# A graph network's kernel: inverse roots of the node stage moved to GpSimd, and three more groups of the second hop counted instead of gathered

## The chip, the cores and the metric

One core of a Trainium2 chip runs the whole program. The metric is the device time of one execution in microseconds (us). The kernel before takes 2430.76 us, the median of three runs (2428.97 to 2431.25).

## The reference

There are 6250 nodes with 256 features and 100,000 edges, sorted by their destination `dst`; `src` is random. Two graph layers follow each other, each inside a residual layer norm.

```python
ei   = concat([x[src], edge_attr])                       # 256 + 64 columns
msg  = sigmoid(ei @ Wg + bg) * (relu(ei @ W1 + b1) @ W2 + b2)
out  = segment_sum(msg, dst) + x
out  = (out - mean(out)) * rsqrt(var(out) + 1e-5) * gamma + beta
x    = layernorm(x + out)                                # second inverse root
deg  = 1 + number of edges into a node;  dinv = rsqrt(deg)
h    = x
twice:  h = segment_sum(h[row] * dinv[row] * dinv[col], col)      # with a loop edge per node
y    = log_softmax(h @ Wl.T + bl)
return layernorm(x + y)
```

So each node needs three inverse square roots in the first layer: of the variance of `out`, of its degree, and of the variance of `x + out`. Each hop sums rows of its sources for each node.

## The kernel before, in words

The nodes lie in 49 blocks of 128 rows, in seven chunks of seven blocks; the edges in 196 groups of 512, four tiles of 128 each. Every engine has its own program, written out in order; semaphores tie them together.

**Setup.** TensorE multiplies x by the first weights (a table `p_table` in memory), while VectorE prepares index tables in pieces, one piece between two tiles (`preparation`), among them the codes by which edges are counted (`code_segment`). It ends with the flag `fits`: whether the edges lie as the plan assumes. All engines but GpSimd branch on it.

**Edge stage.** GpSimd gathers four tiles of `p_table` rows a group (L870, two slots). TensorE computes gate and message and scatters them to the rows of `agg` by a one-hot matrix; ScalarE and VectorE split numbers in upper and lower halves between. As edges are sorted, a chunk's sums are complete at a known group, and its **node stage** is then woven into the later groups: `node_piece` (L2005) gives VectorE 69 small pieces a chunk, spread evenly in number over the groups until the next chunk (`node_in_edges`, L2083). The pieces are statistics of seven blocks, the inverse roots, two row passes, statistics again, a root, a shift. An inverse root is `newton` (L1984): a bit trick and three Newton steps, eleven instructions on a column of 7 or 14 elements per partition, each waiting for the one before. Two roots (variance and degree) are made together, then copied to `dinv` (one piece more); the third has eleven pieces of its own. ScalarE scales the finished rows. The last chunk (6) comes after the edges, with nothing woven around it. GpSimd also adds beta to 49 blocks between its gathers (L878).

**First hop.** The first 124 groups (`DENSE`) are not gathered: for them a matrix of counts is built, block by block of destinations, and multiplied with all rows of h. A build (L1090) is a product of two one-hot tiles that VectorE makes (`make_codes`, L2123); ScalarE evacuates it into `counts` (L1535). A block takes 49 product steps. Four blocks (a *segment*) fit in `counts`; blocks that are done are kept in memory for the second hop. 20 blocks are counted, in 5 segments. The other 72 groups are gathered by GpSimd from `hop_table` (four slots of rows, L870) and scattered by TensorE (L1171); a *turn* is one such group, and the plan (`Dense.turns`) puts builds and steps between its scatters.

**Second hop.** The same with the kept counts: the last four blocks are still on chip and go first, interleaved, then 16 come back through a ring of three buffers that lies in the room of `counts`. 110 steps go ahead of the first turn (`STEPS_AHEAD`). `plan_last` (L571) gives each turn steps up to a cost of 500, less 100 for the scatter and 130 for each tile of the **last stage**: when a chunk's sums are complete, its tiles are turned, multiplied with Wl (L1185, L1195), and softmax and layer norm follow on VectorE and ScalarE; per chunk there is a finish (L2240) with two table loads of ScalarE ahead of it. Two tiles a turn are allowed once the steps are used up. The last chunk's seven tiles come after the last turn. The room of the codes is that of the last stage's buffers.

Of the kernel before, what the change touches and what calls it, by code (L numbers as in the profile page):

```python
# [20 lines left out]
DENSE = 124  # L21
BLOCKS = 4
SEGMENTS = 5
# [10 lines left out]
LAST_COST, LAST_TURN, STEPS_AHEAD, SPREAD_FROM = 130, 500, 110, 14  # L34
# [23 lines left out]
class Dense:  # L58
# [7 lines left out]
    def __init__(self, nodes, edges, blocks):  # L66
        self.tiles = DENSE * TILES
# [8 lines left out]
        for k in range(SEGMENTS):  # L76
            self.first.append(0 if k == 0 else min(u for u, (n, many, _) in enumerate(self.units)
                                                   if self.upper[n + many] >= self.span * k))
            self.last.append(max(u for u, (n, _, _) in enumerate(self.units) if self.lower[n] < self.span * (k + 1)))
# [3 lines left out]
        self.blocks = BLOCKS * SEGMENTS  # L83
        self.steps = self.blocks * blocks
        self.per_block = blocks

# [45 lines left out]
    def touches(self, e):  # L132

        n, _, width = self.unit(e)
        return min((self.upper[n] + width - self.span * self.segment(e)) // P, BLOCKS - 1)
# [6 lines left out]
    def banks_of(self, e):  # L142


        wide = self.unit(e)[2] * self.per_block > 512
        return [2 * (e % 2), 2 * (e % 2) + 1] if wide else [e % 4]
# [13 lines left out]
    def turns(self, groups):  # L160
# [3 lines left out]
        complete = [self.complete(m) for m in range(self.blocks - 2)]  # L164
        for _ in range(groups):
            can = sum(self.per_block for last in complete if last < entry) - step
            on_tensor, on_scalar = SCATTER_COST, 0
            while entry < self.entries and self.free_after(entry) * self.per_block <= step:
# [9 lines left out]
        assert entry == self.entries and step == self.steps - 2 * self.per_block  # L178
# [8 lines left out]
def gnn_kernel(nc, x, src, dst, edge_attr, W1, b1, W2, b2, Wg, bg, gamma, beta, Wl, bl, out):  # L187
# [19 lines left out]
    ND, NE, NA, NM = plan.tiles, plan.entries, plan.tile_entries, plan.blocks  # L207
# [3 lines left out]
    DR = DENSE // 2  # L211
    SPARSE = NG - DENSE
    WIDEST = max(width for _, _, width in RUNS)
    PITCH = plan.span + WIDEST
    assert DENSE % 2 == 0 and (RUN + 1) * P < 2048 and plan.first[0] == 0 and SHARED < plan.first[1]
    assert all((end - first) % many == 0 for first, end, many, _ in plan.runs)
    assert all(w * NB <= 512 or w % 2 == 0 and w * NB <= 1024 for _, _, w in RUNS)
    entry_ends, step_ends = plan.turns(SPARSE)
# [5 lines left out]
    counts_saved = nc.dram_tensor("counts_saved", (NM - BLOCKS, P, NB, P), F16, kind="Internal").ap()  # L224

    with ExitStack() as ctx:
# [38 lines left out]
        ROW = 4 * ND  # L265


        def scratch(name, k, dt=F32):
            return at(name, 75264 + k * ROW if k < 3 else 99904 + (k - 3) * ROW, [P, ND], dt)
# [81 lines left out]
        covered = sb("covered", [P, 2])  # L351
# [4 lines left out]
        low_c = sb("low_c", [P, ND])  # L356
# [3 lines left out]
        first_of_hop = sb("first_of_hop", [P, SPARSE])  # L360
        next_of_hop = sb("next_of_hop", [P, SPARSE])

# [13 lines left out]
        NODE_PIECES, OWN_ROWS = 6 * CHUNK + 27, 3  # L376
# [4 lines left out]
        guess = at("guess", NODE_AT + 544, [P, 2, CHUNK])  # L381
        term = at("term", NODE_AT + 608, [P, 2, CHUNK])
# [13 lines left out]
        node_work node_rows node_scaled counts_cleared w_l_stored final_loaded  # L396
# [64 lines left out]

        HOP_PAIRS = (2 * PAIRED - DENSE) // 2
        assert 0 < 2 * HOP_PAIRS <= SPARSE

        def add_of(turn):

            return turn // 2 if turn < 2 * HOP_PAIRS else turn - HOP_PAIRS

        def opens_bank(turn):
            return turn == 0 or add_of(turn) != add_of(turn - 1)  # L470

        def closes_bank(turn):
            return turn == SPARSE - 1 or add_of(turn) != add_of(turn + 1)

        def adds_of(turns):

            return add_of(turns - 1) + closes_bank(turns - 1) if turns else 0

        def adds_through(turns):

            return add_of(turns - 1) + 1 if turns > 0 else 0

        def bank_of_turn(k, turn):

            n = add_of(turn)
            return 6 + n % 2 if k == 0 or turn < SPREAD_FROM else (6, 7, 0, 1)[n % 4]

        def turns_added(k, turn):

            return max([add_of(t) + 1 for t in range(turn)  # L490
                        if add_of(t) < add_of(turn) and bank_of_turn(k, t) == bank_of_turn(k, turn)], default=0)
# [40 lines left out]

        def rows_until(c):
# [3 lines left out]
        MIXED = (NM - 1) // CHUNK  # L537
        MIXED_FIRST, MIXED_END, LATEST = CHUNK * MIXED, CHUNK * (MIXED + 1), CHUNK * (NC - 1)
        turn_over = [(CHUNK * c, CHUNK * (c + 1)) for c in range(MIXED)] + [(MIXED_FIRST, NM - 2)]
        turn_over += [(NM, MIXED_END + CHUNK)] + [(CHUNK * c, CHUNK * (c + 1)) for c in range(MIXED + 2, NC - 1)]  # L540
        turn_over += [(LATEST, NB - 3), (NB - 3, NB), (NM - 2, NM)]
# [3 lines left out]
        assert MIXED_FIRST < NM - 2 and NM < MIXED_END and complete[MIXED] > DENSE >= complete[MIXED - 1]  # L545
# [4 lines left out]
        KEPT_BLOCKS = NM - BLOCKS  # L550
        late_blocks = list(range(KEPT_BLOCKS, NM)) + list(range(CHUNK * MIXED, KEPT_BLOCKS)) + list(range(CHUNK * MIXED))
        assert sorted(late_blocks) == list(range(NM)) and sorted(late_rows) == list(range(NB))

        def late_step(step):


            if step < BLOCKS * NB:
                return step % BLOCKS, step // BLOCKS
            return BLOCKS + step // NB - BLOCKS, step % NB

        def late_done(steps):
            return steps // NB if steps >= BLOCKS * NB else 0

        def late_bank(i):
            return i if i < BLOCKS else 4 + i % 2
# [1886 lines left out]
```

## Time and profile before

| | us |
|---|---|
| median of three runs | 2430.76 |
| the profiled execution | 2430.64 |
| its span, first to last instruction | 2428.6 |

Busy shares of the span: TensorE (PE) 93%, its weight loads (PEld) 73%, VectorE (DVE) 82%, ScalarE (ACT) 68%, GpSimd (POOL) 60%. The stages, by the timeline: setup to about 128 us, edge stage to about 1504, the last chunk's node stage to about 1528, first hop to about 2016, second hop with the last stage to the end.

In the rows, matmuls overlap: their durations are longer than their distance, so the pace is read from starts or from counts. "idle before ... <- X" names what the engine waited for; "issue" means it waited for nothing that the profile shows. Spans on GpSimd are rough; distances of starts are better.

### The profile page before, as it was taken

The page shows a single profiled execution, that of the slowest core. Times are in us where ns is not written, and L with a number is a line of the kernel's source. Part 1 is how long each engine was busy: PE and PEld are TensorE (multiplying, and loading weights), DVE is VectorE, ACT ScalarE, POOL GpSimd, SP SyncE. Part 2 cuts the span into 40 slices and gives each one's busy share as a digit, 9 for nine tenths or more (in the row PEclk, how much of TensorE's full clock was granted, in tenths as well). Part 3 has the DMA queues.
Part 4 walks back from the last instruction along what each step waited for, and adds up shares of the span by engine and source line. Part 5 has one row for each costly group of instructions (what it writes and reads, how often), then busy time and mean ns, then how long its engine had stood idle before and what let it go on. Part 6 is the DMA issues. An engine that isn't in the chain of part 4 may idle for free. (4 is left out here: it accounts for less than half of the span.)

```text
span 2428.6 us, 47825 instructions
## 1 busy us (share of the span) xinstructions
PE 2261.5 (93%) x15564; PEld 1772.0 (73%) x15564; DVE 1992.2 (82%) x4785; ACT 1650.4 (68%) x3212; POOL 1453.5 (60%) x1427
## 2 busy tenths in 40 slices
PE   8979999999999999999999996689999999999973
PEld 4479999999999999999999985144455554555542
DVE  4869999999999989989999999998888863536664
ACT  2168888888888889898998886367777641112233
POOL 0056777777666566555555551367666754777773
PEclk9989999999999999999999998799999999999996
DMA  7366666666666666656656552345666626776652
GB/s 234 135 186 191 188 190 190 192 188 177 175 176 176 176 176 188 188 173 183 190 179 185 176 169 84 98 133 144 169 165 168 171 68 199 266 255 202 210 161 82
DMA packets 276204, 422.37 MB, mean 174 GB/s; under 512 B 127666, under 2 KB 198596, under 8 KB 273908
## 3 DMA queue, kind: packets, MB, share of 16 engines
q0 software_dynamic: 90368, 281.11, 39.2%
q1 hardware_dynamic: 170076, 116.99, 16.1%
q10 hardware_dynamic: 15512, 21.17, 2.5%
q8 instruction: 131, 2.15, 0.4%
q14 instruction: 117, 0.96, 0.1%
HBM read 354.78 MB, written 64.37 MB: 173 GB/s over the span
## 5 line engine op out<-in xcount | busy, mean ns | idle before, releaser
L870 POOL DMA_INDIRECT gathered<-p_table,src_t x784 | 817.4, 1043 | 579.4 <-issue 293.4
L870 POOL DMA_INDIRECT gathered<-hop_table,src_t x576 | 582.6, 1012 | 336.8 <-issue 156.4
L1039 PE MATMUL banks<-w_hi,hidden_hi 128*128 128x256 f32 x1568 | 461.6, 294 | 10.2 <-ACT banks L1420 9.8
L1039 PE MATMUL banks<-w_lo,hidden_hi 128*128 128x256 f32 x1568 | 442.3, 282 | 0.0
L1039 PE MATMUL banks<-w_hi,hidden_lo 128*128 128x256 f32 x1568 | 441.8, 282 | 0.0
L1535 ACT CAST counts<-banks 128x588 f32 (+4 forms) x460 | 309.5, 673 | 120.9 <-ACT counts L1535 54.6
L1903 DVE SCALAR_TENSOR_TENSOR hidden_lo<-banks,hidden_hi 128x512 fp32r<-128x512 f32 x392 | 268.5, 687 | 65.0 <-ACT hidden_hi L1406 62.4
L1039 PEld LDWEIGHTS banks<-w_hi,hidden_hi 128*128 128x128 f32 x1568 | 297.6, 190 | 19.2 <-ACT banks L1420 12.4
L1039 PEld LDWEIGHTS banks<-w_lo,hidden_hi 128*128 128x128 f32 x1568 | 298.5, 190 | 0.0
L1039 PEld LDWEIGHTS banks<-w_hi,hidden_lo 128*128 128x128 f32 x1568 | 297.8, 190 | 0.0
L1128 PE MATMUL banks<-parts,counts 128*128 128x512 f16 x980 | 292.4, 378 | 1.5 <-ACT counts L1535 1.4
L1923 DVE TENSOR_TENSOR msg_lo<-room,msg_hi 128x512 fp32r<-128x512 f32 x392 | 279.8, 714 | 8.2 <-ACT msg_hi L1413 8.1
L1413 ACT CAST msg_hi<-room 128x512 fp32r<-128x512 f32 x392 | 244.0, 622 | 57.5 <-DVE room L1915 56.9
L1915 DVE TENSOR_TENSOR room<-banks,gate 128x512 f32<-128x512 f32 x392 | 269.5, 687 | 11.6 <-issue 4.2
L1101 PE MATMUL banks<-codes,low_hot 128*128 128x294 f16 (+4 forms) x787 | 219.6, 336 | 56.3 <-DVE codes L2140 42.0
L1171 PE MATMUL banks<-gathered,hot_half 128*128 128x256 f16 x1152 | 221.3, 282 | 41.2 <-DMA gathered<-hop_table,src_t 40.9
L1406 ACT ACTIVATE hidden_hi<-banks 128x512 fp32r<-128x512 f32 x392 | 235.8, 602 | 2.4 <-PE banks L1016 2.2
L1016 PE MATMUL banks<-ident,gathered 128*128 128x128 f32 x1568 | 235.3, 272 | 0.0
L1420 ACT COPY banks<-bias_core 128x512 f32<-128x512 f32 x392 | 234.7, 599 | 0.0
L1171 PEld LDWEIGHTS banks<-gathered,hot_half 128*128 128x128 f16 x1152 | 112.5, 100 | 167.4 <-DMA gathered<-hop_table,src_t 51.8
L1016 PEld LDWEIGHTS banks<-ident,gathered 128*128 128x128 f32 x1568 | 196.4, 140 | 52.3 <-issue 0.4
L2172 DVE TENSOR_TENSOR hot_half<-wide,lo_t 128x512 f16<-128x512 f16 x144 | 98.4, 686 | 153.4 <-PE banks L1171 152.0
(222 smaller groups left out, 5088.3 us busy)
## 6 DMA issues: line engine op xcount, KB each, us to landing
ea<-in_edge_attr SPq DMA_DIRECT2D x196, 128.0 KB, 3.3
counts_saved<-counts SPq DMA_DIRECT2D x16, 1568.0 KB, 9.6
ring<-counts_saved SPq DMA_DIRECT2D x16, 1568.0 KB, 8.7
gathered<-p_table,src_t POOLq DMA_INDIRECT x784
p_table<-p_t ACTq DMA_DIRECT2D x48, 256.0 KB, 2.0
gathered<-hop_table,src_t POOLq DMA_INDIRECT x576, 3.0
hop_table<-parts SPq DMA_DIRECT2D x10, 896.0 KB
x_saved<-x_room SPq DMA_DIRECT2D x7, 896.0 KB, 6.0
```

Of the source, the lines that this page charges most:

```text
L870: pool.indirect_dma_start(out=rows[:, n % slots, j, :], out_offset=None, in_=table[:, :], in_offset=bass.IndirectOffsetOnAxis(ap=src_t[:, ...
L1016: last = nc.tensor.matmul(banks[:, k, turned_at(j)], gathered[:, s, j, columns], ident[:, :], start=False, stop=j == TILES - 1, is_transpo ...
L1039: last = nc.tensor.matmul(banks[:, 4 + half, j % 2 * H:(j % 2 + 1) * H], lhs, rhs, start=False, stop=n == len(products) - 1, skip_group_ch ...
L1128: last = nc.tensor.matmul(banks[:, 4 + m % 2, 0:H2], counts[:, b, P * (m % BLOCKS):P * (m % BLOCKS + 1)], parts[:, b, :], start=place_in = ...
L1171: last = nc.tensor.matmul(banks[:, bank_of_turn(k, turn), 0:H], hot_half[:, turn % HOT_TURNS * TILES + j, :], hop_rows[:, turn % HOP_SLOTS ...
L1406: nc.scalar.activation(hidden_hi[s][k], banks[:, k, :], ACT.Relu).then_inc(S["hidden_upper"], 1)
L1413: nc.scalar.copy(msg_of(msg_hi, s, half), msg_of(msg, s, half)).then_inc(S["msg_upper"], 1)
L1420: nc.scalar.copy(banks[:, 4 + half, :].rearrange("p (j n) -> p j n", j=2), bias_core.unsqueeze(1).to_broadcast([P, 2, H])).then_inc(S["cor ...
L1535: nc.scalar.copy(in_blocks_of(e, coming.pop(0) + shared, width - shared), product_of(e, int(shared))).then_inc(S["evac_done"], 1)
L1903: nc.vector.scalar_tensor_tensor(out=hidden_lo[s][k], in0=banks[:, k, :], scalar=0.0, in1=hidden_hi[s][k].bitcast(F32), op0=ALU.max, op1=A ...
L1915: nc.vector.tensor_tensor(msg_of(msg, s, half), banks[:, 4 + half, :].rearrange("p (j n) -> p j n", j=2), gate[s][:, 2 * half:2 * half + 2 ...
L1923: nc.vector.tensor_tensor(msg_of(msg_lo, s, half), msg_of(msg, s, half), msg_of(msg_hi, s, half).bitcast(F32), ALU.subtract).then_inc(S[f" ...
```

## The change

Roots. `newton` goes. A chunk has 46 pieces instead of 69. GpSimd computes base to the power of an exponent column of -0.5 into `deviation` and `dinv` (`make_roots`): two instructions after piece 16, one after piece 45, placed in its gather order behind a group that `roots_behind` gives; the last chunk's, and those of the fifth that fall behind the gathers, come after them. VectorE waits for them ahead of its second row pass and of the shift. Pieces 0 to 45 are spread over all but the last two groups of a chunk, the shift stands in the last. GpSimd gets a branch on `fits`, with the register load and the setting of the exponent ahead of its first gather.

Counts. The first hop counts 124 groups in 20 blocks as before. The second counts 127 groups in 21 blocks and gathers 69. Block 20 is a sixth segment; with what the added groups put into blocks 18 and 19 there are 26 more builds (entries 460 to 485), made at the start of the second hop: one before each of the steps 0, 12, 28, 36 and 44, six after 49 steps, five in each of the first three turns. They use the bank pairs 2, 3 and 4, 5. Three blocks (18, 19, 20) are multiplied from the chip, one after the other, 18 come back through the ring. 49 steps go ahead; a turn has a cost of 520. `covered`, the checks and the tables have room for both ends. By the plan, steps end in turn 61 of 69, and tiles come at turns 18 to 31 and 40 to 53 (one each) and 62 to 68 (two each); before, steps ended in turn 56 of 72 and two-tile turns were 58 to 64.

```diff
-DENSE = 124
+DENSE = (124, 127)
 BLOCKS = 4
-SEGMENTS = 5
+SEGMENTS = 6
+COUNTED = (20, 21)
+ON_CHIP = 3
-LAST_COST, LAST_TURN, STEPS_AHEAD, SPREAD_FROM = 130, 500, 110, 14
+LAST_COST, LAST_TURN, STEPS_AHEAD, SPREAD_FROM = 130, 520, 49, 15
+BUILDS_AHEAD, BUILDS_A_TURN = (0, 12, 28, 36, 44) + (49,) * 6, 5
...
-        NODE_PIECES, OWN_ROWS = 6 * CHUNK + 27, 3
+        ROOTS_AT, NODE_PIECES, OWN_ROWS = (2 * CHUNK + 2, 6 * CHUNK + 3), 6 * CHUNK + 4, 3
...
+        def piece_slots(c):
+            groups = begins[c + 1] - begins[c]
+            parts_of = ((0, groups - 2, 0, ROOTS_AT[1]), (groups - 1, groups, ROOTS_AT[1], NODE_PIECES))
...
+        def roots_behind(c, n):
+            return begins[c] + (min(i for i, end in enumerate(node_slots[c]) if end >= ROOTS_AT[n]) - 1) // 6 + 4
...
         def late_step(step):
-            if step < BLOCKS * NB:
-                return step % BLOCKS, step // BLOCKS
-            return BLOCKS + step // NB - BLOCKS, step % NB
+            return step // NB, step % NB
...
+            sp.wait_ge(S["evac_done"], NE)
             sp.wait_ge(S["w_l_stored"], 16)
...
+            def make_roots(c, n):
+                pool.wait_ge(S["node_work"], NODE_PIECES * c + ROOTS_AT[n])
+                if n == 0:
+                    wait_count(pool, S["node_rows"], CHUNK * (c - 1))
+                nc.gpsimd.tensor_tensor(deviation[:, c % 2, 0, :], squares[:, 0, :], exponent[:, :], ALU.pow).then_inc(
+                    S["roots_made"], 1)
+                if n == 0:
+                    nc.gpsimd.tensor_tensor(dinv[:, CHUNK * c:CHUNK * (c + 1)], squares[:, 1, :], exponent[:, :],
+                                            ALU.pow).then_inc(S["roots_made"], 1)
+            pool.wait_ge(S["fits_known"], 1)
+            nc.gpsimd.memset(exponent[:, :], -0.5).then_inc(S["exponent_set"], 1)
+            pool.wait_ge(S["exponent_set"], 1)
+            in_order = pool.value_load(fits[0:1, 0:1], min_val=0, max_val=1)
+            with pool.If(in_order):
+                for g in range(NG):
+                    gather_rows(g)
+                    for c in range(NC - 1):
+                        for n in range(2):
+                            if roots_behind(c, n) == g:
+                                make_roots(c, n)
...
             pool.wait_ge(S["hop_stored1"], 16 * all_turned)
-            for g in range(DENSE, NG):
-                gather(hop_table[1], hop_rows, HOP_SLOTS, DENSE, "h1_gathered", (("h1_scattered", 1),), g)
+            for g in range(DENSE[1], NG):
+                gather(hop_table[1], hop_rows, HOP_SLOTS, DENSE[1], "h1_gathered", (("h1_scattered", 1),), g)
...
                     for step in range(STEPS_AHEAD):
+                        if step in BUILDS_AHEAD:
+                            build(EARLIER + BUILDS_AHEAD.index(step))
                         multiply_late(step)
+                    for e in range(EARLIER + BUILDS_AHEAD.index(STEPS_AHEAD), late_entries[0]):
+                        build(e)
...
-                if q < 13:
-                    return newton(c, q + 2 * L, 2 * L + 2, squares[:, :, :], 2)
-                if q == 13:
-                    worked(c, 2 * L + 12)
-                    return nc.vector.tensor_copy(dinv[:, tiles], deviation[:, c % 2, 1, :])
...
                 if n == 1:
                     if j == 0:
                         dve.wait_ge(S["beta_added"], CHUNK * (c + 1))
+                        dve.wait_ge(S["roots_made"], 3 * c + 2)
...
-                if q < 12:
-                    return newton(c, q + 6 * L + 14, 6 * L + 15, squares[:, 0:1, :], 1)
-                if q == 12:
-                    worked(c, 6 * L + 25)
+                if q == 1:
+                    dve.wait_ge(S["roots_made"], 3 * c + 3)
                     return nc.vector.scalar_tensor_tensor(out=shift[:, c % 2, :], in0=moments[:, 1, :, 0],
```

## Rows read from the trace of the kernel before

**Rows 1.** By stage: length; busy us (count) of PE, PEld, DVE, ACT, POOL; clock; DMA; GB/s.

```profile
420.00:677.00 257.00, 257.00 (x2048) 246.99 (x2047) 239.61 (x417) 223.19 (x455) 191.90 (x179) 1.00 0.62 182
1058.00:1184.00 126.00, 124.98 (x982) 118.89 (x981) 117.84 (x257) 113.75 (x232) 75.44 (x73) 1.00 0.63 187
1184.00:1314.00 130.00, 127.87 (x990) 120.40 (x989) 120.22 (x262) 115.55 (x235) 74.35 (x72) 1.00 0.61 182
1314.00:1432.00 118.00, 114.10 (x871) 106.19 (x870) 112.28 (x253) 102.39 (x207) 64.13 (x65) 1.00 0.60 177
```

**Rows 2.** Chain of waits of the page, shares of the span by line.

```profile
POOL gathered L870 10%; PE banks L1128 5%; ACT counts L1535 5%; PE banks L1101 2%; PE banks L1171 2%; PE banks L1154 2%; DVE codes L2140 1%; DVE low_hot L2133 1%; DMA gathered<-hop_table,src_t 0%; ACTq L1535 0%; DVE hot_half L2172 0%; DMA hop_table<-parts 0%; PE banks L1104 0%; DVE counts L2154 0%; DVE agg L2162 0%
```

**Rows 3.** Timeline of GpSimd in the second hop; start, duration, what, idle before.

```profile
2028.35 0.95 POOL L870 DMA_INDIRECT gathered<-hop_table,src_t  x1 [42.80 <-DMA hop_table<-parts]
...
2179.77 0.95 POOL L870 DMA_INDIRECT gathered<-hop_table,src_t  x1 [0.30 <-PE banks L1171]
...
2393.81 0.95 POOL L870 DMA_INDIRECT gathered<-hop_table,src_t  x1 [0.30 <-issue]
```

**Rows 4.** Timeline of TensorE in the second hop: product steps and starts of turns.

```profile
2015.61 24.77 PE L1154 MATMUL banks<-parts,counts 128*128 128x512 f16 x114
...
2045.19 0.38 PE L1171 MATMUL banks<-gathered,hot_half 128*128 128x256 f16 x2
...
2050.16 0.38 PE L1171 MATMUL banks<-gathered,hot_half 128*128 128x256 f16 x2
...
2095.30 0.38 PE L1171 MATMUL banks<-gathered,hot_half 128*128 128x256 f16 x2
...
2099.85 0.38 PE L1171 MATMUL banks<-gathered,hot_half 128*128 128x256 f16 x2
```

**Rows 5.** Timeline of GpSimd and of VectorE at the first gather.

```profile
128.06 1.10 POOL L870 DMA_INDIRECT gathered<-p_table,src_t  x1 [98.99 <-issue]
...
127.96 0.86 DVE L1895 TENSOR_TENSOR ea_turned_sb<-banks,ea_turned_sb 64x256 fp32r<-64x256 f32 x2 [0.84 <-issue]
```

**Rows 6.** Timeline of VectorE between the edge stage and the first hop.

```profile
1504.32 0.15 DVE L1997 SCALAR_TENSOR_TENSOR term<-term,squares 128x7 f32<-128x7 f32 x1
...
1510.53 0.17 DVE L1989 TENSOR_SCALAR term<-squares 128x14 int32<-128x14 int32 x1
...
1512.90 2.85 DVE L2030 SCALAR_TENSOR_TENSOR agg<-agg,moments,gamma_all 128x256 f32<-128x256 f32 x7
```

**Rows 7.** Timeline of GpSimd and of TensorE, one gather and its use.

```profile
1329.07 0.94 POOL L870 DMA_INDIRECT gathered<-p_table,src_t  x1 [2.34 <-ACT banks L1437]
...
1340.05 0.40 PE L1013 MATMUL banks<-ea_turned_sb,w_e_hi 128*128 128x512 f32 x1
```

**Rows 8.** Groups by line, VectorE, 419 to 677 and 1314 to 1432; count | busy, mean ns.

```profile
L1923 DVE TENSOR_TENSOR msg_lo<-room,msg_hi 128x512 fp32r<-128x512 f32 x76 | 59.0, 776 | 0.6 <-ACT msg_hi L1413 0.6
...
L1923 DVE TENSOR_TENSOR msg_lo<-room,msg_hi 128x512 fp32r<-128x512 f32 x32 | 21.8, 681 | 0.1
```

**Rows 9.** Groups by line and shape, whole span: an add on GpSimd and on VectorE.

```profile
L878 POOL TENSOR_TENSOR x_room<-x_room,beta_all 128x256 f32<-128x256 f32 x49 | 48.5, 991 | 0.9
...
L2229 DVE TENSOR_TENSOR x_rows<-x_rows,logit_rows 128x256 f32<-128x256 f32 x42 | 17.5, 416 | 0.0
```

**Rows 10.** Groups by line and shape, whole span: the widest evacuations.

```profile
L1535 ACT CAST counts<-banks 128x784 f32 x40 | 34.8, 869 | 20.1 <-PE banks L1104 18.0 <-ACT counts L1535 2.1
```

**Rows 11.** DMA issues of the page: engine, count, us from issue to landing.

```profile
gathered<-hop_table,src_t POOLq DMA_INDIRECT x576, 3.0
```

**Rows 12.** Timeline of VectorE in the tail.

```profile
2401.66 0.17 DVE L2243 TENSOR_TENSOR last_less<-less_top,lse 128x7 f32<-128x7 f32 x1 [2.11 <-issue]
...
2404.03 0.48 DVE L2214 SCALAR_TENSOR_TENSOR logit_rows<-banks,dinv,bias_l 128x256 f32<-128x256 f32 x1 [0.39 <-PE banks L1195]
...
2409.08 0.45 DVE L2214 SCALAR_TENSOR_TENSOR logit_rows<-banks,dinv,bias_l 128x256 f32<-128x256 f32 x1
...
2410.53 0.45 DVE L2214 SCALAR_TENSOR_TENSOR logit_rows<-banks,dinv,bias_l 128x256 f32<-128x256 f32 x1
```

More of the change, by code:

```diff
@@ L82, in __init__, with base @@
         self.entries, self.tile_entries = self.start[-1], self.tile_start[-1]
-        self.blocks = BLOCKS * SEGMENTS
-        self.steps = self.blocks * blocks
+        self.early = min(e for e in range(self.entries) if self.unit(e)[0] == DENSE[0] * TILES)
+        self.steps = [counted * blocks for counted in COUNTED]
         self.per_block = blocks
+    def base(self, k):
+        return self.span * k
     def tiles_of_segment(self, k):
@@ L163, in turns @@
         entry_ends, step_ends = [entry], [step]
-        complete = [self.complete(m) for m in range(self.blocks - 2)]
+        complete = [self.complete(m) for m in range(COUNTED[0] - 2)]
         for _ in range(groups):
@@ L177, in turns @@
             step_ends.append(step)
-        assert entry == self.entries and step == self.steps - 2 * self.per_block
+        assert entry == self.early and step == self.steps[0] - 2 * self.per_block
         return entry_ends, step_ends
@@ L206, in gnn_kernel @@
     plan = Dense(N, E, NB)
-    ND, NE, NA, NM = plan.tiles, plan.entries, plan.tile_entries, plan.blocks
+    ND, NE, NA = plan.tiles, plan.entries, plan.tile_entries
+    EARLIER = plan.early
     SHARED = plan.shared
@@ L571, in plan_last @@
         def plan_last():
-            ends, halves = [STEPS_AHEAD], []
-            for turn in range(SPARSE):
+            ends, halves, entries = [STEPS_AHEAD], [], [EARLIER + len(BUILDS_AHEAD)]
+            for turn in range(SPARSE[1]):
                 tiles = 0
@@ L579, in plan_last @@
                     c = LAST[len(halves) // CHUNK]
-                    if turn <= complete[c] - DENSE or dense_until(c) and (turn < 1 or late_done(ends[-2]) < dense_until(c)):
+                    if turn <= complete[c] - DENSE[1] or dense_until(c) and (
+                            turn < 1 or late_done(ends[-2]) < dense_until(c)):
                         break
-                    if tiles and ends[-1] < plan.steps:
+                    if tiles and ends[-1] < plan.steps[1]:
                         break
@@ L1302, in _ @@
                     hop_anywhere(k)
-            for half in range(2 * SPARSE, last_half):
+            for half in range(2 * SPARSE[1], last_half):
                 last_stage(half)
@@ L2299, in hop @@
                     if turn and k == 1:
-                        for i in range(late_done(ends[turn - 1]), late_done(ends[turn])):
+                        for i in range(late_done(ends[turn - 1]) if turn > 1 else 0, late_done(ends[turn])):
                             add_dense(1, i)
@@ L2389, in hop_anywhere @@
                 else:
-                    for half in range(2 * SPARSE):
+                    for half in range(2 * SPARSE[1]):
                         last_stage(half)
@@ L2427, in _ @@
                 hop_anywhere(1)
-            for half in range(2 * SPARSE, last_half):
+            for half in range(2 * SPARSE[1], last_half):
                 last_stage(half)
```

408 lines of the change are left out of this document (227 added, 181 removed).

## The prediction, made before the change was run

> **What bounds the kernel now.** Read first the table by stage. From 420 to 677 us TensorE is busy the whole time and issues 2048 matmuls in 257 us, 7.97 a us: the edge stage runs at TensorE's own pace there. From 1058 on it does not: 982 matmuls in 126 us, 990 in 130, 871 in 118 [rows 1]. At 7.97 a us these would have taken 123.2, 124.2 and 109.3 us, so 2.8, 5.8 and 8.7 us are lost while chunks 2, 3 and 4 of the node stage are woven in, and VectorE is busy 94%, 92% and 95% of those stretches. VectorE sets the pace there, in part.
>
> Then the chain of waits: its largest share is the line that issues gathers [rows 2]. The timeline of GpSimd says where: in the second hop it issues 288 gathers from 2028.35 to 2393.81, one each 365.46 / 287 = 1.273 us, with 0.30 us between, and the one that had to look at TensorE (2179.77) waited no longer than the others [rows 3]. So the second hop is as long as its gathers, 5.09 us a turn of four. TensorE runs beside it: a product step takes 24.77 / 114 = 0.217 us and a turn with 19 steps 2050.16 - 2045.19 = 4.97 us, so scattering one group costs 4.97 - 19 x 0.217 = 0.85 us; a turn with 12 steps and a tile of the last stage takes 2099.85 - 2095.30 = 4.55, so a tile 1.1 [rows 4]. Turn for turn it keeps just below GpSimd's 5.09.
>
> **The change part by part**, against the profiled execution (2430.64 us, a span of 2428.6 and 2.0 around it; the median of the runs shown is 2430.76, 0.1 away).
>
> *Setup, +2.* VectorE prepares a sixth segment and two more cover columns, and the last pieces come two tiles later; GpSimd now waits for the verdict, sets the exponent, loads a register and branches ahead of its first gather, which starts at 128.06, when the tables are stored; everything after waits for that gather. VectorE needs 0.84 us for its own register load and branch [rows 5]. I take 0.9 for that, 0.5 for the exponent and its wait, 0.6 for the preparation; ends 0.5 and 5, as no row has a branch on GpSimd.
>
> *Edge stage, -11.* Per chunk 23 of 69 pieces go from VectorE. Twelve such pieces span 1510.53 to 1512.90 [rows 6], 0.198 each, so 4.55 us a chunk. Chunks 0 and 1 have nothing lost to win back (1 us at most). Chunk 2 can return most of its 2.8 (2.0), chunk 3 of its 5.8 (4.0: ScalarE's 14 rows stand in the first eight groups and hold the rest), chunk 4 all 4.6 of its 8.7, chunk 5, with ten groups in step, some 2, and chunk 1 0.4: 13.0. The pieces are also spread evenly now; before, big pieces stood close together and Newton's small ones apart. The new waits of VectorE (first roots before the second row pass) have seven pieces ahead of them, more than a group of time. GpSimd's two powers stand behind a gather: GpSimd sat idle for 2.34 us ahead of the one at 1329.07, so a short operation fits in [rows 7]. What they cost VectorE: while GpSimd adds beta, VectorE's subtraction of the message takes 776 ns, later, without such adds, 681 [rows 8]: 76 x 95 ns = 7.2 us over 38 adds of 0.99 us [rows 9], 0.19 each. 18 powers: up to 3.4, I take 2 off. Ends: -19 (all that is lost in the late stages returned) and -3 (ScalarE holds it).
>
> The Trainium skill, page "SBUF — State Buffer", section "SBUF: two separate sides", says that VectorE with two inputs from SBUF and GpSimd share a port pair: whichever starts first has it for its whole instruction, and the other is blocked. The rows agree in kind, with 0.19 us an add; by the whole length, 18 powers of 1 us would cost 18 us and this part would come out at +5.
>
> *Between edge stage and first hop, -4.3.* Here VectorE alone sets the time. Five Newton pieces of chunk 5 stand behind the last window add, from 1504.32: 5 x 0.198 = 1.0 go. For chunk 6 the twelve from 1510.53 to 1512.90 go, 2.37, and the powers run beside the next seven row passes, which need no root: hidden if the two take under the 2.85 of those passes. The eleven of the second root (2.2 us) become one power with a handover on either side and nothing beside it [rows 6]. No row shows a power. An add of 36 times the elements takes GpSimd 0.99 us against 0.416 on VectorE [rows 9]; a power costs more than an add per element but has few. Ends 0.2 and 5 us; I take 1.0, that row, plus 0.3 for the handovers: 2.2 - 1.3 = 0.9.
>
> The Trainium skill, page "GPSIMD Engine Reference", section "4. When to use GPSIMD", speaks against the move: elementwise work belongs on VectorE, GpSimd being about twice as slow for two inputs. The rows show 2.4. By that alone a power would take some 0.4 us and this part would be -4.9; the rule weighs one instruction for one, where here one stands for eleven.
>
> *First hop, 0.* The same 124 groups, builds and product steps. VectorE makes three codes more at its end and SyncE keeps two blocks more (128 x 49 x 128 x 2 bytes, 1.6 MB, each) before the table of the second hop; both come in turns in which TensorE is busy with products.
>
> *Second hop, -14.3.* Groups 124 to 126 are no longer gathered: 12 x 1.273 = 15.3 less. Added on TensorE: 49 steps (10.6 us) and 26 builds. Evacuating one of 784 columns takes ScalarE 0.87 us [rows 10], with its waits some 1.1, an estimate, and that paces them. Five stand among the first 49 steps: from 2015.6, where such steps begin [rows 4], 49 x 0.217 and 5 x 0.4 (an estimate from twice 392 columns at the pace of a step's 512) go to 2028, and six more at 1.1 end near 2035. The first group is issued by 2028.35 + 4 x 1.273 and lands 3.0 us later [rows 11], near 2036; before, the steps ahead lasted to 2015.61 + 24.77 = 2040.4, and TensorE was 4 us late. The other 15 fill three turns of some 5.3 us. From there a turn of 20 steps takes 20 x 0.217 + 0.85 = 5.19 us against GpSimd's 5.09, one with 13 steps and a tile 4.55 + 0.22 = 4.77. The plan has 15 long turns, 14 with a tile, 8 long, 14 with a tile, 7 long, then seven with two tiles: TensorE falls back 1.5 us, catches up, and stays within the four turns that the row slots allow. So GpSimd stays the bound. VectorE's codes slow GpSimd's gathers a little in the first turns: +1 (0 to 2). If the cover goes, each us that TensorE loses beyond the slots is a us of time.
>
> *Tail, +4.* Before, all tiles but the last seven were done by turn 64 of 72, and finishing the sixth chunk (2401.66) fell into VectorE's wait for the first of the seven (2404.03). Now the last two-tile turn is the last turn. A tile (1.1) stands between the last group's scatters, and VectorE's passes on the tile before it ahead of the last add (+1.5). Two tiles precede the seven on VectorE, each 2410.53 - 2409.08 = 1.45 us [rows 12], 2.9 in all; the wait of 2.4 hides most of it (+0.5). The finish comes behind the third of the seven, where nothing hides its 2 us (+2). Ends +1 and +8 (two table loads of ScalarE also move here).
>
> Sum: 2430.64 + 2 - 11 - 4.3 + 0 - 14.3 + 4 = **2407.0 us**.
>
> **Rivals.** *ScalarE or TensorE holds the late edge groups.* For it: ScalarE is busy 87 to 90% there and has row work in half of each chunk's groups; against: in the rows VectorE is the busier one. The edge part is then -2, and the time 2416.
>
> *TensorE becomes the bound of the second hop.* For it: long turns of 5.19, a build chain of three engines at the start, later loads of the counts. Against: it was 4 us late before without any harm. If builds take 1.5 instead of 1.1 us, 26 x 0.4 = 10 us come late, some return in tile turns: 8 us of the gain go, 2415.
>
> *The power is slow, and the kernel slower than before.* GpSimd is the gathering engine, with two slots: after a power the next gather is late. A gather that starts at 1329.07 is used at 1340.05 [rows 7]; less four issues (5 us) and 3 of landing that leaves 3, with the idle 2.3 some 5.3 us per chunk. With 5 us a power, two cost 10: 4.7 us of TensorE's time in each of six chunks (28), while between the stages 3 x 5 - 7.8 = 7 is added instead of 4.3 less. With the edge gain kept that is 2407 + 28 + 11 = 2446. It turns from about 4 us a power. Against: 896 elements are few.
>
> *The powers hold VectorE up for their whole length*, 18 x 1.0 instead of the 2 that I took: 2423. Against it the 0.19 us of [rows 8]. The rule on the shared ports is the Trainium skill's, above.
>
> *More is returned:* the late groups reach TensorE's pace and the tail costs 2: 2398.
>
> **How the numbers follow.** Forecast 0.58 (own range 2401 to 2412), ScalarE or TensorE in the edges 0.16, TensorE in the second hop 0.11, slow power 0.05, blocked VectorE 0.03, more 0.07. The range that holds 8 of 10 leaves out the slow power, the blocked VectorE and the far ends of the others: 2395 to 2421. A change under 0.2% (4.9 us) can't be told from none. Faster: 0.58 + 0.07 + 0.27 + part of 0.03, less a little for what I priced by far rows: 0.88. Same 0.07, slower 0.05.
>
> **What would show it.** Edge groups of chunk 4 at 7.1 us instead of 118 / 16 = 7.38; the powers beside the row pass of chunk 6, and the first build some 4 us earlier against the last window add; 276 gathers at 1.27 us with no wait for TensorE; some 39 us from the last gather to the end where it was 2428.6 - 2393.8 = 34.8. I am wrong if two powers take over 2.85 us, if GpSimd waits for scatters in the second hop, or if TensorE's pace in the late groups does not rise.

## The result, and the profile after

The changed kernel takes 2411.38 us (median of 4 runs, 2410.79 to 2413.97) against 2430.81 of the kernel before: ratio 0.9924, 95% interval 0.9911 to 0.9936, 19.4 us faster. Forecast were 2407.0, in 2395 to 2421. The profiled execution took 2410.93, with a span of 2409.1. Cut at the same events in both traces, in us:

| from | to | before | after | difference | forecast |
|---|---|---|---|---|---|
| start | first gather | 128.06 | 130.62 | +2.6 | +2 |
| first gather | last window add of the edges | 1375.87 | 1360.47 | -15.4 | -11 |
| that add | first build of the first hop | 24.57 | 21.24 | -3.3 | -4.3 |
| first build | first gather of the second hop | 499.85 | 497.78 | -2.1 | 0 |
| first gather | last gather | 365.46 | 354.67 | -10.8 | -14.3 |
| last gather | end | 34.79 | 44.32 | +9.5 | +4 |

So the second hop's shorter list gave 10.8 us and the end took 9.5 back. The edge stage, by windows of the changed kernel (length; busy us and count of PE, PEld, DVE, ACT, POOL; clock; DMA; GB/s), answers to [rows 1]:

```profile
420.00:677.00 257.00, 257.00 (x2043) 246.58 (x2042) 240.70 (x417) 223.20 (x456) 183.39 (x179) 1.00 0.63 183
1058.00:1184.00 126.00, 125.98 (x1002) 120.87 (x1002) 118.27 (x240) 116.59 (x237) 82.22 (x79) 1.00 0.64 189
1184.00:1314.00 130.00, 130.00 (x1033) 124.68 (x1032) 122.57 (x249) 120.48 (x246) 83.97 (x80) 1.00 0.64 189
1314.00:1432.00 118.00, 116.13 (x899) 109.31 (x898) 114.23 (x238) 106.02 (x215) 70.22 (x70) 1.00 0.61 181
```

At 7.97 matmuls a us, 0.3, 0.4 and 5.2 us are lost in the three late windows, where it was 2.8, 5.8 and 8.7. Yet VectorE is as busy as before: 118.27, 122.57 and 114.23 us against 117.84, 120.22 and 112.28. It does more of the groups' work in the same time; it was not left with more idle time.

The timeline of GpSimd at its first gather answers to [rows 5]; the branch and register load stand between its two lines:

```profile
128.80 0.10 POOL L959 MEMSET exponent<- 128x7 f32 x1 [99.72 <-DMA p_table<-p_t]
130.62 1.11 POOL L926 DMA_INDIRECT gathered<-p_table,src_t  x1 [1.72 <-issue]
```

Between the stages, timelines of VectorE and of GpSimd, for [rows 6]:

```profile
1496.65 2.85 DVE L2112 SCALAR_TENSOR_TENSOR agg<-agg,moments,gamma_all 128x256 f32<-128x256 f32 x7
1500.14 2.07 DVE L2120 SCALAR_TENSOR_TENSOR x_room<-agg,deviation,x_room 128x256 f32<-128x256 f32 x5 [0.64 <-issue]
...
1507.56 0.17 DVE L2134 SCALAR_TENSOR_TENSOR shift<-moments,deviation 128x7 f32<-128x7 f32 x1 [1.59 <-POOL deviation L952]
```

```profile
1496.82 1.65 POOL L952 TENSOR_TENSOR deviation<-squares,exponent 128x7 f32<-128x7 f32 x1 [8.37 <-DVE squares L2107]
1498.45 1.60 POOL L955 TENSOR_TENSOR dinv<-squares,exponent 128x7 f32<-128x7 f32 x1
1506.05 1.48 POOL L952 TENSOR_TENSOR deviation<-squares,exponent 128x7 f32<-128x7 f32 x1 [6.00 <-DVE squares L2131]
```

A power takes 1.48 to 1.65 us here, 1.48 to 2.0 in the whole trace. Two take 3.23 together, more than the 2.85 of the seven row passes beside them, so VectorE waits 0.64; for the third it waits 1.59. The seven passes take 2.85 us beside the powers as they did without [rows 6]: VectorE is not held up. The Trainium skill, page "SBUF — State Buffer", section "SBUF: two separate sides", has VectorE and GpSimd exclude each other for a whole instruction where VectorE has two operands in SBUF; the measurement here differs, and it decides.

The second hop, timeline of GpSimd, for [rows 3], and of VectorE beside it:

```profile
2010.11 0.95 POOL L926 DMA_INDIRECT gathered<-hop_table,src_t  x1 [42.67 <-DMA hop_table<-parts]
...
2078.45 1.14 POOL L926 DMA_INDIRECT gathered<-hop_table,src_t  x1 [0.30 <-issue]
2079.89 0.95 POOL L926 DMA_INDIRECT gathered<-hop_table,src_t  x1 [0.30 <-issue]
2081.14 0.95 POOL L926 DMA_INDIRECT gathered<-hop_table,src_t  x1 [0.30 <-issue]
2082.39 0.95 POOL L926 DMA_INDIRECT gathered<-hop_table,src_t  x1 [0.30 <-issue]
2083.64 1.14 POOL L926 DMA_INDIRECT gathered<-hop_table,src_t  x1 [0.30 <-issue]
...
2364.78 0.94 POOL L926 DMA_INDIRECT gathered<-hop_table,src_t  x1 [0.30 <-issue]
```

```profile
2078.07 0.69 DVE L2252 TENSOR_TENSOR hot_half<-wide,lo_t 128x512 f16<-128x512 f16 x1 [4.50 <-PE banks L1262]
...
2083.26 0.69 DVE L2252 TENSOR_TENSOR hot_half<-wide,lo_t 128x512 f16<-128x512 f16 x1 [3.46 <-PE banks L1262]
```

GpSimd never waits for TensorE, as forecast, but a gather comes each 354.67 / 275 = 1.290 us, not 1.273. In the lines shown one gather of the turn takes 1.14 instead of 0.95: the one into whose first 0.31 us VectorE's one-hot tile reaches. That tile is released by TensorE's scatters, so it comes once in TensorE's long turn of 5.19 us, and GpSimd's turn of four is 5.19 as well, with the same offset of 0.38 us, for nine turns in a row from 2072.00. Of 68 turns of GpSimd 30 take 5.14 to 5.21 us; in the kernel before it is 3 of 71, and most take 5.0. These 30 hold about half of the 10.9 us by which the gathers lie above 1.25 us each; the rest stands in the first turns, where VectorE makes codes beside them, and in single long issues.

The tail, timeline of VectorE, for [rows 12]:

```profile
2372.34 0.48 DVE L2268 SCALAR_TENSOR_TENSOR agg<-banks,first_of_hop,agg 128x256 f32 x1 [0.72 <-issue]
...
2375.83 0.48 DVE L2295 SCALAR_TENSOR_TENSOR logit_rows<-banks,dinv,bias_l 128x256 f32<-128x256 f32 x1 [2.62 <-ACT expo L1647]
...
2385.62 0.13 DVE L2324 TENSOR_TENSOR last_less<-less_top,lse 128x7 f32<-128x7 f32 x1
...
2393.91 0.48 DVE L2295 SCALAR_TENSOR_TENSOR logit_rows<-banks,dinv,bias_l 128x256 f32<-128x256 f32 x1 [1.17 <-PE banks L1288]
```

From the first line (the last add) to the last tile's start it is 21.6 us. In the kernel before it was 14.7:

```profile
2398.68 0.48 DVE L2188 SCALAR_TENSOR_TENSOR agg<-banks,first_of_hop,agg 128x256 f32 x1 [4.11 <-PE banks L1171]
...
2413.42 0.45 DVE L2214 SCALAR_TENSOR_TENSOR logit_rows<-banks,dinv,bias_l 128x256 f32<-128x256 f32 x1
```

### The profile page after: what moved, and what is told of

Read it like the earlier page. It is cut to its first block and busy times, and to the rows that moved or that the text cites. A ratio compares the mean times of both kernels' runs of the same rounds, so it can differ in the third digit from the quotient of the medians.

```text
span 2409.1 us, 48070 instructions
## 1 busy us (share of the span) xinstructions
PE 2263.9 (94%) x15666; PEld 1775.6 (74%) x15666; DVE 1993.6 (83%) x4691; ACT 1671.3 (69%) x3238; POOL 1472.3 (61%) x1437
## 5 line engine op out<-in xcount | busy, mean ns | idle before, releaser
L1634 ACT CAST counts<-banks 128x588 f32 (+4 forms) x486 | 331.4, 682 | 129.8 <-ACT counts L1634 58.6
L1192 PE MATMUL banks<-codes,low_hot 128*128 128x294 f16 (+4 forms) x839 | 232.4, 335 | 54.9 <-DVE codes L2220 37.3
L1262 PE MATMUL banks<-gathered,hot_half 128*128 128x256 f16 x1128 | 213.5, 274 | 22.5 <-DMA gathered<-hop_table,src_t 22.5
L1495 ACT CAST ea_turned_sb<-banks 64x256 fp32r<-64x256 f32 x392 | 144.5, 369 | 121.2 <-PE banks L1091 116.0
L1245 PE MATMUL banks<-parts,ring 128*128 128x512 f16 x882 | 226.1, 379 | 0.0
```

The costliest lines, as they stand in the source:

```text
L1192: last = nc.tensor.matmul(banks[:, bank, 0:each], low[:, :], code[:, each * n:each * (n + 1)], start=opens, stop=closes and (n > 0 or not ...
L1262: last = nc.tensor.matmul(banks[:, bank_of_turn(k, turn), 0:H], hot_half[:, turn % HOT_TURNS * TILES + j, :], hop_rows[:, turn % HOP_SLOTS ...
L1634: nc.scalar.copy(in_blocks_of(e, coming.pop(0) + shared, width - shared), product_of(e, int(shared))).then_inc(S["evac_done"], 1)
```

## The experiments

Stages as above, in us, each from one profiled execution; times are medians of five runs or more (four of e7), ratios to the kernel before on the same chip.

| kernel | time | ratio, interval | first gather | edges | between | gathers | last gather to end |
|---|---|---|---|---|---|---|---|
| e1 roots alone | 2412.70 | 0.9931, 0.9917 to 0.9944 | 130.88 | 1360.07 | 21.23 | 366.63 | 34.35 |
| e2 counts alone | 2430.92 | 1.0004, 0.9995 to 1.0013 | 129.25 | 1378.67 | 24.62 | 354.85 | 44.88 |
| e3 Newton, new places | 2429.11 | 0.9997, 0.9988 to 1.0006 | 127.97 | 1376.37 | 23.65 | 365.81 | 34.93 |
| e4 two waits moved | 2411.07 | 0.9922, 0.9908 to 0.9936 | 128.77 | 1361.73 | 20.51 | 355.11 | 47.65 |
| e5 small steps put back | 2413.46 | 0.9937, 0.9923 to 0.9950 | 128.75 | 1362.86 | 21.36 | 365.18 | 34.66 |
| e6 powers twice | 2426.81 | 0.9993, 0.9984 to 1.0002 | 130.55 | 1376.35 | 21.22 | 367.07 | 34.26 |
| e7 other order of the tail | 2398.76 | 0.9873, 0.9858 to 0.9889 | 128.46 | 1359.88 | 20.51 | 354.43 | 35.03 |
| e8 shorter turns | 2393.05 | 0.9852, 0.9838 to 0.9865 | 127.23 | 1360.58 | 20.51 | 347.90 | 35.20 |
| e9 Newton, by time | 2421.50 | 0.9964, 0.9950 to 0.9977 | 128.08 | 1368.51 | 24.77 | 366.07 | 34.45 |
| e10 powers, old places | 2415.83 | 0.9942, 0.9929 to 0.9956 | 130.09 | 1362.88 | 21.24 | 366.10 | 34.82 |
| e11 shorter turns, by time | 2393.31 | 0.9845, 0.9832 to 0.9859 | 128.10 | 1360.15 | 20.51 | 350.62 | 35.02 |
| e12 register load ahead | 2419.58 | 0.9965, 0.9951 to 0.9978 | 127.02 | 1366.19 | 24.58 | 366.66 | 34.28 |

How far one trace can be trusted: the kernel before and e2 have the same edge stage and differ by 2.8 us there; the changed kernel, e1, e4, e7 and e8, whose edge stages are nearly the same, by up to 1.9. A difference below some 3 us in that column is not told apart from chance.

**Which half brings the time.** e1 puts the roots part of the diff into the kernel before, e2 takes it out of the changed kernel, e3 moves Newton's pieces only:

```diff
-                        node_stage(c, NODE_PIECES * slot // slots, NODE_PIECES * (slot + 1) // slots)
+                        node_stage(c, node_slots[c][slot], node_slots[c][slot + 1])
```

> The kernel before with the roots alone: powers on GpSimd, 46 pieces a chunk, spread as in the change; 124 groups and 20 blocks counted in both hops as before. Theory A (the change's gain is the roots': the second hop's shorter gather list is paid back by its own tail): the edge stage some 15 us shorter, the stretch between the stages 3, the first gather 2 to 2.5 later, the second hop as before: 2413 to 2416. Rival B (the terms add up as in the prediction, the counts bring about 10 of the 19 us): 2421 or more.

> The changed kernel with Newton's steps back on VectorE, 69 pieces spread over all groups as before; 127 groups in 21 blocks in the second hop. Theory A: gathers end 11 us earlier after the first, the stretch from the last gather to the end is 9 to 10 longer: 2428 to 2431. Rival B: 2419 to 2422.

> The kernel before, all 69 pieces still on VectorE, but pieces 0 to 67 spread over all but the last two groups of a chunk and the shift in the last one, as the change has it. Theory A (what VectorE gets rid of is the number of small instructions): edge stage within 3 us of before, 2428 to 2434, sooner slower as the same pieces stand in fewer groups. Rival C (the gain came from the new places of the pieces): edge stage 8 us or more shorter, 2422 or less.

The roots alone bring nearly all of it, the counts alone nothing that can be measured: theory A. In e2 the last gather comes 10.6 us sooner after the first, and the end takes 10.1 more. New places alone (e3) change nothing, which at this point spoke for the number of instructions.

**Two waits, moved.** e4 has GpSimd wait for the stored tables behind the branch instead of ahead of it, and VectorE's second row pass wait for one power:

```diff
-                        dve.wait_ge(S["roots_made"], 3 * c + 2)
+                        dve.wait_ge(S["roots_made"], 3 * c + 1)
```

> The changed kernel with two waits moved: GpSimd's exponent, register load and branch stand ahead of its wait for the stored tables, and VectorE's second row pass waits for the first of the two powers only (the degree's root is needed later). Theory: the first gather 1.5 to 1.9 us earlier, between the stages the 0.6 us wait ahead of the last chunk's second row pass goes: 2408.5 to 2410. Rival: the branch is fetched only when it is taken, so the first gather comes as late as before, and the time stays at 2411.

Both stages moved as expected: first gather at 128.77, 1.85 earlier; 20.51 between the stages, 0.73 less. The branch costs nothing once something is waited for behind it: the first gather now waits 5.58 us for the stored tables. The time, 2411.07, missed the 2408.5 to 2410 of the theory and was that of the changed kernel within its interval: runs went from 2407.8 to 2414.5, and the profiled one, the slowest, has a tail of 47.65. These savings are shown in the stages, not in the total.

**Price of small instructions and of powers.** On top of e1, e5 gives VectorE 23 short instructions a chunk, e6 doubles GpSimd's powers of chunks 0 to 5:

```diff
+                            nc.vector.tensor_single_scalar(spare[:, 0, :], place[:, 0:1].to_broadcast([P, CHUNK]), 1.0,
+                                                           ALU.mult).then_inc(S["spare_done"], 1)
```

```diff
+                    nc.gpsimd.tensor_tensor(spare[:, 0, :], squares[:, 0, :], exponent[:, :], ALU.pow).then_inc(
+                        S["spare_done"], 1)
```

> The roots alone (124 groups counted in both hops), and 23 small instructions on 7 columns put back on VectorE in each of chunks 0 to 5, spread evenly over the chunk's groups, each waiting for the one before; their results are used nowhere. Theory A (the edge stage pays for every small instruction of VectorE in its late groups): the edge stage comes back to 1373 to 1377 us, the kernel to 2425 to 2429. Rival C (something else of the change freed the late groups): 2412 to 2417.

> The roots alone, and every power of chunks 0 to 5 made twice, first into spare columns used nowhere: 18 more powers of 1.5 us on GpSimd in the edge stage. Theory (a power in the edge stage is free: gathers have the slack, VectorE is not held up): edge stage within 2 us, 2411 to 2414. Rival D (a power takes 0.1 to 0.2 us of VectorE, as an add of beta does): 2414 to 2416. Rival E (it holds VectorE for its whole length): 18 x 1.5 = 27 us, 2430 or more.

Theory A's reason fell with e5. All 138 instructions are there (group by line: count, min/median/max ns, first and last start):

```profile
L2119 DVE TENSOR_SCALAR spare<-place x138: 131/160/399, 687.5 to 1492.2; 128x7 f32<-128x7 f32 x138
```

and the edge stage is 2.8 us longer, no more than chance gives, and not 13 to 17. In e6 it is 16.3 us longer, and the theory of a free power fell; the time, 2426.81, is near neither D nor E, and VectorE's subtraction of a message takes 683 ns on average as in e1. What grew is a wait: from 680 to 1480 us ScalarE waits 15.5 us for gathered rows, in e1 0.8. The timeline of GpSimd shows where:

```profile
1105.80 0.95 POOL L888 DMA_INDIRECT gathered<-p_table,src_t  x1 [0.30 <-issue]
1106.77 1.57 POOL L916 TENSOR_TENSOR spare<-squares,exponent 128x7 f32<-128x7 f32 x1
1108.34 1.93 POOL L919 TENSOR_TENSOR spare<-squares,exponent 128x7 f32<-128x7 f32 x1
1110.24 1.47 POOL L921 TENSOR_TENSOR deviation<-squares,exponent 128x7 f32<-128x7 f32 x1
1111.69 1.58 POOL L924 TENSOR_TENSOR dinv<-squares,exponent 128x7 f32<-128x7 f32 x1
1113.46 1.02 POOL L888 DMA_INDIRECT gathered<-p_table,src_t  x1 [0.18 <-issue]
```

and the timelines of ScalarE and TensorE what it does:

```profile
1123.64 1.11 ACT L1495 COPY banks<-gathered 128x512 f32<-128x512 f32 x2 [4.34 <-DMA gathered<-p_table,src_t]
1123.71 0.47 PE L1071 MATMUL banks<-ea_turned_sb,w_e_hi 128*128 128x512 f32 x1 [3.99 <-issue]
```

Four powers, 6.55 us in a row between two gathers, leave TensorE idle for 4, so by estimate only some 2.6 us had room there, where the prediction reckoned 5.3 a chunk. That is the mechanism of the prediction's slow power; one pair, 3.2 to 3.5 us, fits all but the 0.8 us that ScalarE waits in e1.

**The tail and the turns.** e7 is e4 with chunk 5 ahead of chunk 1 in the last stage, e8 is e7 with cheaper turns:

```diff
-        LAST = [2, 3, 0, 4, 1, 5, NC - 1]
+        LAST = [2, 3, 0, 4, 5, 1, NC - 1]
```

```diff
-LAST_COST, LAST_TURN, STEPS_AHEAD, SPREAD_FROM = 130, 520, 49, 15
+LAST_COST, LAST_TURN, STEPS_AHEAD, SPREAD_FROM = 100, 500, 49, 15
```

> The changed kernel with the two waits moved as before, and the order of the chunks in the last stage changed so that chunk 5 (ready from turn 58) comes ahead of chunk 1 (ready when the steps end): tiles one a turn at turns 58 to 61, two a turn from 62 to 66, none in 67 and 68. Theory (the tail is long because two chunks' tiles and a finish stand behind the last scatter): from the last gather to the end 35 to 37 us instead of 44 to 48, the kernel 2400 to 2404. Rival F (the tail is VectorE's and ScalarE's own work, which only moves): 2408 or more.

> The kernel of the run before with turns at a cost of 500 and tiles at 100: 19 steps a turn (4.97 us on TensorE), 14 with a tile; the same number of turns until the steps end. Theory G (a long turn of 20 steps, 5.19 us, holds GpSimd's gathers to 5.19 a turn, through VectorE's one-hot tile that then always stands on the same gather): the 276 gathers take 349 to 351 us instead of 354.7, the kernel some 4 us less than the run before. Rival H (the gathers are slower by chance or by traffic): 354 to 356 us.

Both went the way of the theories, a little further than forecast (2398.76 us in e7, 347.90 us of gathers in e8). In e7 the end is 35.03 us, as before the change; the last add starts at 2367.81 and the last tile 13.6 us later (timeline of VectorE):

```profile
2367.81 0.48 DVE L2272 SCALAR_TENSOR_TENSOR agg<-banks,first_of_hop,agg 128x256 f32 x1 [0.22 <-DVE agg L2272]
...
2371.07 0.17 DVE L2328 TENSOR_TENSOR last_less<-less_top,lse 128x7 f32<-128x7 f32 x1 [2.39 <-issue]
...
2381.43 0.45 DVE L2299 SCALAR_TENSOR_TENSOR logit_rows<-banks,dinv,bias_l 128x256 f32<-128x256 f32 x1
```

The finish of the sixth chunk falls into VectorE's wait of 2.39 us again, as in [rows 12]. So the counts do bring time once the end lets them through: e7 is 13.9 us below e1, of which e4's two waits hold some 2.6. Whether the other order would have helped without the counts was not run. In e8 a turn on TensorE is 2067.85 - 2062.88 = 4.97 us (timeline of TensorE, scatters that open a turn):

```profile
2062.88 0.38 PE L1266 MATMUL banks<-gathered,hot_half 128*128 128x256 f16 x2
...
2067.85 0.38 PE L1266 MATMUL banks<-gathered,hot_half 128*128 128x256 f16 x2
```

and the gathers take 347.90 / 275 = 1.265 us each. Of 68 turns of GpSimd only 5 take 5.14 to 5.21 us; in e11, which has the same second hop, it is 4, and the gathers take 350.62. The edit also puts one step more into a turn with a tile, so it does not change the long turns alone. e8 is 36 us below the kernel before; e8 and e11 are the fastest here and not told apart.

**What Newton's steps had cost.** With instructions as such ruled out, e9 spreads Newton's 69 pieces by their time, e10 has powers but the old places, e11 is e8 with its pieces spread by time:

```diff
-                        node_stage(c, NODE_PIECES * slot // slots, NODE_PIECES * (slot + 1) // slots)
+                while q < NODE_PIECES and sum(PIECE_US[:q]) + PIECE_US[q] / 2 <= sum(PIECE_US) * (slot + 1) / slots:
+                    q += 1
```

```diff
+            before = [(NODE_PIECES + 23) * slot // slots for slot in range(slots + 1)]
+            return [min(n, 16) if n <= 28 else n - 12 if n <= 57 else 45 if n < 69 else 46 for n in before]
```

> The kernel before with all 69 pieces still on VectorE and in the same order, but spread over a chunk's groups by their time (0.4 us for a row pass, 0.35 for statistics, 0.2 for a step of Newton's, 0.1 for an aggregate) instead of by their number. Theory J (the late groups suffered from where the long pieces stood: Newton's short steps took places of their own, and the row passes were packed into the groups that were left): edge stage 1360 to 1366 us, the kernel 2417 to 2421 without GpSimd's help. Rival K (Newton's chain itself, in which each step waits for the one before, holds VectorE up): edge stage within 3 us of 1376, 2427 to 2432.

> The roots alone, by GpSimd's power, with the 46 pieces in the places that they had among the 69: nothing stands where Newton's steps stood, and the row passes are packed as before. Theory J: the edge stage returns to 1372 us or more, 2424 to 2428. Rival K: it stays at 1360 to 1363, 2411 to 2415.

> The kernel of the run with turns at a cost of 500, with the 45 pieces of a chunk ahead of the shift spread by their time instead of by their number. Theory J: as short aggregates take no places of their own either, the edge stage gains another 1 to 4 us, 2389 to 2392. Rival K: 2393 as it was.

e10 speaks against J: 13.0 us are won in the old places. The new places add 2.8 (e1 against e10), no more than chance gives; with Newton's steps still there, places by time are worth 7.4 (e9, between J and K). e11 gave nothing. So the steps themselves cost, though 23 others in their stead (e5) did not. The waits of VectorE from 900 to 1480 us in the kernel before (us in total, times, longest) name a difference:

```profile
DVE hidden_lo L1903 <- ACT hidden_hi L1406: 11.1, 46, 0.3
DVE agg L1951 <- issue: 10.1, 18, 1.3
```

The window add waits 10.1 us for nothing that the profile shows; in the changed kernel 0.9, in e5 1.5. Its timeline in the kernel before:

```profile
1411.36 0.68 DVE L1923 TENSOR_TENSOR msg_lo<-room,msg_hi 128x512 fp32r<-128x512 f32 x1
1411.96 0.16 DVE L1992 TENSOR_SCALAR guess<-term 128x7 int32<-128x7 int32 x1
1412.15 0.17 DVE L1995 TENSOR_TENSOR term<-guess 128x7 f32<-128x7 f32 x1
1412.99 0.49 DVE L1951 SCALAR_TENSOR_TENSOR agg<-banks,first_row,agg 128x257 f32 x1 [0.67 <-issue]
...
1427.38 0.68 DVE L1923 TENSOR_TENSOR msg_lo<-room,msg_hi 128x512 fp32r<-128x512 f32 x1
1427.99 0.15 DVE L2002 SCALAR_TENSOR_TENSOR deviation<-term,guess 128x7 f32<-128x7 f32 x1
1428.17 0.17 DVE L2053 SCALAR_TENSOR_TENSOR shift<-moments,deviation 128x7 f32<-128x7 f32 x1
1429.62 0.49 DVE L1951 SCALAR_TENSOR_TENSOR agg<-banks,first_row,agg 128x257 f32 x1 [1.28 <-issue]
```

Two short pieces, the second waiting for the first, stand both times between the last long instruction and the add; the add's register load, which the profile does not record, comes behind them. e12 only moves that load ahead of the last two places of a group:

```diff
+                if known:
+                    load_row(2 * i + s - 1)
                 node_work_at(4)
...
-                row = dve.value_load(at, min_val=0, max_val=NB - 1)
+                row = rows_ahead.pop(g) if isinstance(g, int) and g in rows_ahead else dve.value_load(at, min_val=0, max_val=NB - 1)
```

> The kernel before, all 69 pieces in their old places, Newton's steps on VectorE; only VectorE's register load for the window add (which block a group's sums go to) is issued earlier: behind the last long instruction of the group's messages, ahead of the last two places for pieces instead of behind them. Theory L (a step of Newton's waits for the one before, so where two stand in those places the register load behind them is issued only when they are done, and its latency of 0.7 to 1.3 us stands bare ahead of the window add: 10.1 us in 18 adds in the trace of before): these waits go, the edge stage is 8 us or more shorter, 2418 to 2423. Rival M (the steps themselves, by their time or by holding VectorE's queue, whatever stands behind them): edge stage within 3 us of 1376, 2427 or more.

Theory L: the edge stage is 9.7 us shorter with all of Newton's steps in place, the time 9 us, and none of the 18 bare waits is left. (e9 keeps 7.9 us of them, so most of its 7.4 came from elsewhere; from what is not shown.) The same add, timeline of VectorE in e12:

```profile
1406.03 0.16 DVE L2000 TENSOR_SCALAR guess<-term 128x7 int32<-128x7 int32 x1
1406.23 0.17 DVE L2003 TENSOR_TENSOR term<-guess 128x7 f32<-128x7 f32 x1
1406.43 0.49 DVE L1959 SCALAR_TENSOR_TENSOR agg<-banks,first_row,agg 128x257 f32 x1
```

The Trainium skill, page "DMA: Bandwidth & Descriptors", section "Latency and other measured facts", gives a `tensor_load`, which this register load is, a floor of about 600 ns; the bare waits of 0.67 and 1.28 us lie above it.

## Why the prediction was right in the sum and where its steps missed

**Setup**, forecast +2, measured +2.6: right. e4 puts 1.85 on branch and exponent, where 1.4 was forecast. The rest, 0.7, is not told apart from chance: kernels with the setup of before start their first gather at 127.0 to 128.1.

**Edge stage**, forecast -11, measured -15.4: the way was right, the term mis-sized and its mechanism wrong. By the windows 2.5, 5.4 and 3.5 us came back where 2.0, 4.0 and 4.6 were forecast. The step "twelve such pieces, 0.198 each, so 4.55 us a chunk" priced a step by its pitch where they stand in a row [rows 6]. Woven in, 138 such instructions cost 2.8 us at most (e5); what cost was the register load behind pairs of them (9.7 us, e12). Taking the steps away gives 13.0 (e10); the 3.3 between e12 and e10, and the 2.8 of the new places, are hardly more than chance and not traced to an instruction. The 2 us taken off for blocked ports rested on 38 adds of beta where the window of [rows 8] holds 27, and were not paid: VectorE's subtraction of a message takes 682 ns on average from 1058 to 1432 us in both kernels.

**Between the stages**, forecast -4.3, measured -3.3: the power's price missed, 1.48 to 1.65 us where 1.0 was taken. The point "I am wrong if two powers take over 2.85 us" did come, with 3.23, and cost 0.64; VectorE's wait for the third power, 1.59 where 1.3 was taken, makes up most of the rest.

**First hop**, forecast 0, measured -2.1: not told apart from chance. Kernels that change nothing there (e3, e9, e12) have 497.5 to 499.4 us for that stretch.

**Second hop**, forecast -14.3, measured -10.8: the count and "no wait for TensorE" held, the gathers' price did not. The +1 for slower gathers was 4.6. The step said that GpSimd stays the bound at 5.09 us a turn because TensorE's 5.19 stays within the slots; it was held to TensorE's turn all the same in long stretches, through VectorE's tile on one gather of the turn. e8 and e11, with 4.97 us a turn, show it by its other side.

**Tail**, forecast +4, measured +9.5, the largest miss. The 1.5 for the tile ahead of the last scatters was 2.7 (1.55 to the scatter and 1.14 to the add). The two tiles and the finish, taken at 0.5 + 2, cost 6.8: the first tile behind the add is still the sixth chunk's, so the wait that was to hide them did not stand there. e7 gives nearly all of the 9.5 us back by order alone.

The sum, 4 us off, holds two errors of opposite sign: the edge stage 4.4 us better, second hop and tail 9.0 worse than forecast. That it came so close is in part luck. The counts, forecast at some -10 with their tail, gave -1.3 in the trace and nothing measurable alone (e2). Of the rivals the slow power is a true mechanism, shown at twice the length (e6), and its price begins below the 4 us a power at which it was to decide: some 6.6 us in a row behind one gather, as of two powers of 3.3, already cost the whole gain of the edge stage.

## What to carry to other kernels

Price a short instruction by what stands behind it on its queue: where it waits for its neighbour, a register load or a wait behind it loses the cover of the long instruction ahead; the "issue" waits of the instruction after next show that, and moving the load alone (9.7 us) gave most of what moving the work gave (13.0). A shorter list on the bound engine is worth only what the last stage can follow, so plan which work stands behind the last transfer before counting the gain. And an engine that another just outruns can still be held to the other's rhythm for long stretches without any wait, through an instruction of a third.

## What the hardware showed that was not expected

GpSimd's power on 7 columns takes 1.48 to 2.0 us, one and a half to two times a gather's issue of 0.95, and does not slow VectorE's row passes beside it (2.85 us for seven, with and without). VectorE's one-hot tile of 0.69 us, reaching 0.31 us into a gather's issue, makes that 1.14 instead of 0.95 us, and the two stayed locked for nine turns in a row. GpSimd's register load and branch take 1.72 us, and nothing when a later wait covers them.
